# Score and maxima products of an attention kernel, two heads side by side in 64-row tiles

**Profile.** The page is one execution under the profiler, slowest core; times in us unless marked ns, Lnnn a source line. Parts: engine busy times, 40 slices in busy tenths (PEclk is TensorE's granted clock), DMA queues, the critical chain, the costliest instruction groups (busy, mean ns, idle before and its releaser), DMA issues.

```text
span 832.3 us, 13943 instructions; the slowest of 8 cores (823.0 to 832.3 us)
## 1 busy us (share of the span) xinstructions
PE 727.0 (87%) x4956; PEld 479.3 (58%) x4956; DVE 481.2 (58%) x1030; ACT 382.8 (46%) x750; POOL 129.1 (16%) x194
## 2 busy tenths in 40 slices
PE   3468699978999999989899996897998899999587
PEld 3345356546655566557676565774566465565385
DVE  4056497458777888876664233225834788882411
ACT  2105455712566776655845742121562046668310
POOL 6001111202112222231212202010101000000200
PEclk9879899999999999999899996998999589999779
DMA  9567644363558665558583137655453212222061
GB/s 198 134 179 207 173 123 108 72 175 84 170 150 211 168 180 160 138 136 247 153 220 96 39 111 224 207 157 135 142 109 77 85 32 73 56 52 80 7 189 65
DMA packets 85113, 110.74 MB, mean 133 GB/s; under 512 B 11677, under 2 KB 73790, under 8 KB 84470
## 3 DMA queue, kind: packets, MB, share of 16 engines
q1 hardware_dynamic: 83126, 109.59, 48.2%
q0 software_dynamic: 1920, 0.26, 0.2%
HBM read 69.12 MB, written 35.81 MB: 126 GB/s over the span
## 4 chain that ended last, share of the span: by engine, by line
PE 66%; DVE 11%; DMA 9%; SPq 8%; issue 3%; ACT 2%; POOL 1%; DVEq 0%; ACTq 0%; POOLq 0%
PE pr L1292 17%; PE po L1311 14%; PE pd L1278 12%; DVE mxC L1128 4%; DMA room<-parts 4%; DMA QS<-scr_q 3%; PE pf L1199 3%; PE pf L1218 2%; PE pf L1247 2%; PE pd L1258 2%; PE pf L1258 2%; PE pf L1226 2%; PE pd L1247 2%; SPq L827 2%; DVE mxS L1128 2%
## 5 line engine op out<-in xcount | busy, mean ns | idle before, releaser
L1012 ACT ACTIVATE ET<-pr 128x512 f32<-128x512 f32 (+1 forms) x510 | 276.8, 595 | 166.4 <-PE pr L1292 160.2
L1128 DVE TENSOR_REDUCE mxC<-pd 128x1 f32<-128x400 f32 (+1 forms) x480 | 244.7, 566 | 64.9 <-PE pd L1278 64.2
L1278 PE MATMUL pd<-KS,QS 128*128 128x400 f32 (+2 forms) x600 | 181.1, 403 | 51.7 <-DMA QS<-scr_q 27.1
L1292 PEld LDWEIGHTS pr<-QS,KS 128*128 128x128 f32 (+1 forms) x1020 | 137.6, 187 | 104.9 <-ACT ET L1012 61.9
L1292 PE MATMUL pr<-QS,KS 128*128 128x256 f32 (+1 forms) x1020 | 190.8, 309 | 0.7 <-ACT ET L1012 0.7
L1311 PE MATMUL po<-ET,V 128*32 128x256 f32 (+1 forms) x2040 | 163.8, 394 | 0.1
L1278 PEld LDWEIGHTS pd<-KS,QS 128*128 128x128 f32 x600 | 108.3, 202 | 79.2 <-issue 33.9
L1128 DVE TENSOR_REDUCE mxS<-pd 128x1 f32<-128x512 f32 x120 | 75.2, 678 | 36.3 <-PE pd L1278 35.8
L906 POOL DMA_DIRECT2D QS<-MT x60 | 33.5, 559 | 293.6 <-DVE MT L1146 293.6
L1311 PEld LDWEIGHTS po<-ET,V 128*32 128x32 f32 (+1 forms) x2040 | 39.9, 107 | 62.6 <-ACT ET L1012 28.6
L894 POOL TENSOR_TENSOR room<-raw,room 128x384 fp32r<-128x384 f32 x40 | 40.3, 1008 | 155.9 <-ACT room L945 155.8
(11 more groups left out here) (107 smaller groups left out, 666.8 us busy)
## 6 DMA issues: line engine op xcount, KB each, us to landing
room<-parts SPq DMA_DIRECT2D x60, 320.0 KB, 4.3
KS<-scr_k SPq DMA_DIRECT2D x90, 150.0 KB, 3.4
parts<-room SPq DMA_DIRECT2D x40, 256.0 KB, 2.4
raw<-ff_w_dram SPq DMA_DIRECT2D x40, 192.0 KB, 3.3
QS<-scr_q SPq DMA_DIRECT2D x60, 100.0 KB
scr_k<-split SPq DMA_DIRECT2D x12, 400.0 KB
scr_q<-split SPq DMA_DIRECT2D x36, 128.0 KB
KS<-scr_k SPq DMA_DIRECT2D x30, 150.8 KB, 3.1
```

Source lines behind the costliest of these rows:

```text
L1012: activation(ET[0:q.rows[k], s % 2, e, :], pr[job % PR][0:q.rows[k], :], ACT.Exp).then_inc(score_free, 1)
L1128: v.reduce_max(mx[q.kind][:, t, h, c:c + 1], pd[no % PD][:, 0:last - first], AX_X).then_inc(unit_free, 1)
L1278: mm(pd[no % PD][:, 0:last - first], queries[:, t * P:(t + 1) * P], keys, start=True, stop=True).then_inc(unit_ready, 1)
L1292: ins = mm(pr[job % PR][0:m, p * TQ:(p + 1) * TQ], keys, queries, start=True, stop=True)
```

**Timings so far.**

- median of 3 runs: 832.91 us (832.61 to 896.36)
- profiled execution, its own time: 834.15 us
- its span, slowest core: 832.3 us
- TensorE products / weight loads: 727.0 / 479.3 us busy
- VectorE / ScalarE / GpSimd: 481.2 / 382.8 / 129.1 us busy
- mean granted TensorE clock: 0.936 of full speed

**Task.**

```python
D, H, DH, CTX, FF_IN = 320, 20, 16, 192, 1280

def _attn(x, ctx, wq, wk, wv, wo, bo, heads):
    q, k, v = heads_of(x @ wq), heads_of(ctx @ wk), heads_of(ctx @ wv)   # (b, heads, rows, 16)
    sim = jnp.einsum('bhid,bhjd->bhij', q, k) * dh ** (-0.5)
    a = jax.nn.softmax(sim, axis=-1)
    out = jnp.einsum('bhij,bhjd->bhid', a, v)
    return out.transpose(0, 2, 1, 3).reshape(b, n, heads * dh) @ wo + bo

for layer in (0, 1):
    h1 = _ln(x, n1_g, n1_b)
    x = _attn(h1, h1, q1, k1, v1, o1_w, o1_b, 20) + x
    h2 = _ln(x, n2_g, n2_b)
    x = _attn(h2, context, q2, k2, v2, o2_w, o2_b, 20) + x
    h3 = _ln(x, n3_g, n3_b)
    a, g = jnp.split(h3 @ ff_w1 + ff_b1, 2, axis=-1)
    x = a * jax.nn.gelu(g, approximate=False) @ ff_w2 + ff_b2 + x
```

**Change tried.** The queries lose their zero-padded copy (`QS` has one plane for both heads of a pair), and a score or maxima product now reads only the 64 rows of its own head, in the upper or lower half of the array. The four score products of a step are issued with the two heads of a pair one behind the other, after one wait for the later of the two banks. Maxima products come in pairs of two heads, up to four in a slot: the first pair after the scores, the second after the weighing. Fills and units take their banks in turn from one pool of four, where a slot with units had given three to the units and one to the fills. The plan is made anew, with 0.20 in place of 0.44 for the scores of a step and up to four units in a slot.

```diff
@@ -62,6 +62,7 @@
 KEY_JOBS = [(c, n, cols) for c in range(KC) for n, cols in CHUNKS]
 
 
+EARLY_UNITS = 2
 STAGE = {"t1": KC, "t2": KC, "t3": KC, "q1": KC, "k1": KC, "q2": KC, "v1": HT, "o1": 2 * HT, "o2": 2 * HT,
          "d1": 1, "d2": 1, "tc": 2 * len(TC_CHUNKS), "k2": KC * len(CHUNKS), "v2a": len(VALUE_FILLS["v2a"]), "v2b": len(VALUE_FILLS["v2b"]),
          "g": FM, "a": FM, "ff2": HT}
@@ -193,11 +194,11 @@
               "q2": 0.14, "k2": 0.55}
 
 BEHIND = {"d1": 0.4, "d2": 0.4, "q1": 4.40, "k1": 2.00, "q2": 4.0, "k2": 1.90, "n1": 2.38, "n2": 4.22, "n3": 3.01}
-SCORES, WEIGH, UNIT, REDUCE, EXPONENTIALS = 0.44, 0.27, 0.00, 0.49, 0.94
+SCORES, WEIGH, UNIT, REDUCE, EXPONENTIALS = 0.20, 0.27, 0.00, 0.49, 0.94
 STAGED, MAXIMA, MOVED, DIVIDED = 4.5, 4.73, 2.10, 5.28
 LOADED_AT = {"x": 1.32, "ctx": 25.05}
 SHORT = ("t1", "t2", "t3", "tc")
-OPEN_LENGTH, MOST_UNITS = 1.6, 3
+OPEN_LENGTH, MOST_UNITS = 1.6, 4
 LATER, LEAD = 4, 0.19
 
 AFTER = {"k2a": 17, "k2b": 53, "k2c": 55, "v2a": 21, "v2b": 40}
@@ -340,9 +341,9 @@
                 part = q.units[unit_at[q.n]][0]
                 if max(staged.get((q.n, -1), 1e9), staged.get((q.n, part), 1e9)) > now:
                     break
-                slot.units.append((q.n, unit_at[q.n]))
-                unit_at[q.n] += 1
-                pe, dve = pe + UNIT, dve + REDUCE
+                slot.units += [(q.n, unit_at[q.n]), (q.n, unit_at[q.n] + 1)]
+                unit_at[q.n] += 2
+                pe, dve = pe + UNIT, dve + 2 * REDUCE
                 if unit_at[q.n] == len(q.units):
                     maxima[q.n] = now + dve + MAXIMA
                     put_due[q.n] = z + 1
@@ -448,26 +449,37 @@
 
 
 
-BANK, BANK_USE, OWNER_BEFORE, _owner, _used = {}, {}, {}, {}, [0] * (1 + PD)
-_unit = 0
+BANK, BANK_USE, UNIT_BANK, OWNER_BEFORE, _owner, _used = {}, {}, [], {}, {}, [0] * (1 + PD)
+_turn, _held, _uses = list(range(1 + PD)), set(), 0
+
+
+def next_bank(user):
+
+    bank = next(b for b in _turn if b not in _held)
+    _turn.remove(bank)
+    _turn.append(bank)
+    OWNER_BEFORE[user] = _owner.get(bank)
+    _owner[bank] = user
+    return bank
+
+
 for _slot in PLAN:
-    for _u in _slot.units:
-        _bank = 1 + _unit % PD
-        OWNER_BEFORE["unit", _unit] = _owner.get(_bank)
-        _owner[_bank] = ("unit", _unit)
-        _unit += 1
+    for _u in _slot.units[:EARLY_UNITS]:
+        UNIT_BANK.append(next_bank(("unit", len(UNIT_BANK))))
     for _p in _slot.places:
-        if _p[0] not in STAGE or _p[3]:
+        if _p[0] not in STAGE:
             continue
         _n = FILL[_p[:3]]
-
-        _open = not any(s.units for s in PLAN if any(o[:3] == _p[:3] for o in s.places)) and _slot.step is None
-        _bank = 1 + _n % PD if _open and _n % (PD + 1) else 0
-        BANK[_n] = _bank
-        OWNER_BEFORE["fill", _n] = _owner.get(_bank)
-        _owner[_bank] = ("fill", _n)
-        _used[_bank] += 1
-        BANK_USE[_n] = _used[_bank]
+        if not _p[3]:
+            BANK[_n] = next_bank(("fill", _n))
+            _used[BANK[_n]] += 1
+            BANK_USE[_n] = _used[BANK[_n]]
+        if last_piece(_p):
+            _held.discard(BANK[_n])
+        else:
+            _held.add(BANK[_n])
+    for _u in _slot.units[EARLY_UNITS:]:
+        UNIT_BANK.append(next_bank(("unit", len(UNIT_BANK))))
 assert sorted(BANK) == list(range(len(FILL)))
 
 
@@ -517,7 +529,7 @@
         cT = sb("cT", [CC, 2, JP])
         V = {"S": sb("V1", [P, TT * VROW + DH]), "C": sb("V2", [P, JT * VROW + DH])}
         KS = sb("KS", [P, 2, 2 * JP + 2 * T], F32R)
-        QS = sb("QS", [P, QUERY_SLOTS, 2, HG // 2, TQ], F32R)
+        QS = sb("QS", [P, QUERY_SLOTS, HG // 2, TQ], F32R)
         ET = sb("ET", [P, 2, 2, 2 * TQ])
         OU = sb("OU", [P, SUM_RING, TQ])
         DEN = {"S": sb("DEN1", [P, TQ]), "C": sb("DEN2", [P, TQ])}
@@ -641,11 +653,13 @@
             return scr[s, layer(s, i) if s[0] == "k" else i]
 
         def score_rows(q, h, n0, cols):
-            return KS[:, h // 2, q.at + n0:q.at + n0 + cols], QS[:, q.slot, h % 2, h // 2, :]
+
+            own = slice(ROWS * (h % 2), ROWS * (h % 2) + ROWS)
+            return KS[own, h // 2, q.at + n0:q.at + n0 + cols], QS[own, q.slot, h // 2, :]
 
         def own_queries(q, e, first, last):
 
-            return QS[ROWS * e + first:ROWS * e + last, q.slot, e, :, :]
+            return QS[ROWS * e + first:ROWS * e + last, q.slot, :, :]
 
         def values(q, k, m, h):
 
@@ -821,7 +835,7 @@
                              V["C"][0:ROWS - DATA, 0:columns].rearrange("r (o n) -> r o n", o=1).to_broadcast([ROWS - DATA, 2, columns])
                              ).then_inc(key_ones, 16)
             sp.wait_ge(queries_zero, 2)
-            zeros = QS[0:SCORE - DATA, 0, 0, 0, :].bitcast(F32).rearrange("r (o n) -> r o n", o=1)
+            zeros = QS[0:SCORE - DATA, 0, 0, :].bitcast(F32).rearrange("r (o n) -> r o n", o=1)
             for s in ("q1", "q2"):
                 for i in range(N):
                     sp.dma_start(scr[s, i][:, DATA:SCORE, :].rearrange("h r n -> r h n"),
@@ -1038,7 +1052,7 @@
             v = nc.vector
             v.memset(MS_flat[:, :].bitcast(F32), 0.0).then_inc(queries_zero, 1)
             v.memset(HS[m_last:P, 1, KC - 1, :].bitcast(F32), 0.0).then_inc(consts, 1)
-            v.memset(QS[:, :, :, :, :].bitcast(F32), 0.0).then_inc(queries_zero, 1)
+            v.memset(QS[:, :, :, :].bitcast(F32), 0.0).then_inc(queries_zero, 1)
             dve.wait_ge(consts, CONSTS)
             v.tensor_copy(identr[:, :], eye[:, :]).then_inc(identr_set, 1)
 
@@ -1125,7 +1139,7 @@
                 c, t, h = q.units[u]
                 first, last = q.parts[c]
                 dve.wait_ge(unit_ready, no + 1)
-                v.reduce_max(mx[q.kind][:, t, h, c:c + 1], pd[no % PD][:, 0:last - first], AX_X).then_inc(unit_free, 1)
+                v.reduce_max(mx[q.kind][:, t, h, c:c + 1], banks[UNIT_BANK[no]][:, 0:last - first], AX_X).then_inc(unit_free, 1)
                 if u == len(q.units) - 1:
                     minus_maxima(q, no)
 
@@ -1159,12 +1173,15 @@
 
             unit = 0
             for slot in PLAN:
-                for _ in slot.units:
+                for _ in slot.units[:EARLY_UNITS]:
                     reduce(unit)
                     unit += 1
                 for place in slot.places:
                     if last_piece(place):
                         beside(place)
+                for _ in slot.units[EARLY_UNITS:]:
+                    reduce(unit)
+                    unit += 1
                 for q in slot.inverts:
                     invert(q)
 
@@ -1260,7 +1277,8 @@
                 if last_piece(place):
                     ins.then_inc(fill_ready, 1)
 
-            def unit(no):
+            def unit_pair(no):
+
                 n, u = UNIT_ORDER[no]
                 q = GROUPS[n]
                 c, t, h = q.units[u]
@@ -1271,26 +1289,29 @@
                     pe.wait_ge(queries_in[q.slot], 32 * (q.uses + 1))
                 if (t, h) == (0, 0):
                     pe.wait_ge(keys_in[q.kind, q.at, c], 32 * (q.key_uses + 1))
-                gone = owner_gone("unit", no)
-                if gone:
-                    pe.wait_ge(*gone)
-                keys, queries = score_rows(q, h, first, last - first)
-                mm(pd[no % PD][:, 0:last - first], queries[:, t * P:(t + 1) * P], keys, start=True, stop=True
-                   ).then_inc(unit_ready, 1)
+                for e in range(2):
+                    gone = owner_gone("unit", no + e)
+                    if gone:
+                        pe.wait_ge(*gone)
+                for e in range(2):
+                    keys, queries = score_rows(q, h + e, first, last - first)
+                    mm(banks[UNIT_BANK[no + e]][:, 0:last - first], queries[:, t * P:(t + 1) * P], keys, start=True, stop=True
+                       ).then_inc(unit_ready, 1)
 
             def scores(s):
                 q, k = STEP[s]
                 m = q.rows[k]
                 if k == 0:
                     pe.wait_ge(max_in[q.n % 2], 32 * (q.n // 2 + 1))
-                for e in range(2):
-                    job = 2 * s + e
-                    if job >= PR:
-                        pe.wait_ge(score_free, job - PR + 1)
-                    for p in range(2):
+                if 2 * s + 1 >= PR:
+                    pe.wait_ge(score_free, 2 * s + 1 - PR + 1)
+                for p in range(2):
+                    for e in range(2):
+                        job = 2 * s + e
                         keys, queries = score_rows(q, 2 * p + e, k * P, m)
                         ins = mm(pr[job % PR][0:m, p * TQ:(p + 1) * TQ], keys, queries, start=True, stop=True)
-                    ins.then_inc(score_ready, 1)
+                        if p:
+                            ins.then_inc(score_ready, 1)
 
             def weigh(s):
                 q, k = STEP[s]
@@ -1316,14 +1337,17 @@
             for slot in PLAN:
                 if slot.step is not None:
```

(9 more changed lines are left out.)

**Predicted.** The prediction took TensorE to set the pace where the change acts, with VectorE a floor in the dense stretch. Gains of 12 + 12 + 11 + 15 = 50 us, less some 3 us, gave 47 us off 832: 786 us, range 762 to 816.

**Effect.** New time over old: 1.0415, so slower.

The changed kernel takes 872.94 us (median; 865.4 to 894.51) against 833.25 us before. The ratio is 1.0415, with a 95% interval of 1.0349 to 1.0481. The forecast was 786 us. Two of the four runs behind 872.94 us were slow ones, with a lower clock on one die, while every ratio in this document is of undisturbed runs alone, in which the changed kernel took 865.4 to 871.5 us, 867.6 us on average.

What follows compares the result with a forecast made beforehand.

Steps and rivals of the forecast that it cites:

- unchanged reductions and exponentials: VectorE's maxima reductions and ScalarE's exponentials keep their number; VectorE's 80.4 us of 100 are a floor in the dense stretch.
- a pair takes the time of one: On TensorE, two heads side by side would halve the products' 241 us at best, 120 us off.
- 24 us in the dense cross-attention of layer 0: From 240 to 340 us, 12 us gained above VectorE's floor and waits for pairs; as much in the next 100 us.
- 11 us in that of layer 1: From 700 to 780 us, TensorE busy 77.5 us and ScalarE 54.4: a gain of 11 us.
- 15 us elsewhere: From 60 to 240 and 600 to 700 us, where projections share TensorE: 15 us together from shorter products.
- the sum of 50 us of gain: Over the whole kernel, 12 + 12 + 11 + 15 = 50 us gained, before some 3 us off for waiting pairs.
- The way to the other side that the prediction named: On TensorE, weight loads don't overlap and pairs wait for two banks: products no shorter, about 840 us, not faster.
- the 3 us that the prediction took off for waiting pairs: Pairs that wait for two free banks at once cost some 3 us, leaving 47 of 50 us.
- about a microsecond: The common pool of four banks only takes away waits of about a microsecond.

**Why the prediction was wrong.**

The prediction was 786 us (762 to 816), faster; the kernel got slower, from 833.25 to 872.94 us in the medians; the ratio is 1.0415.

**The main cause is the new plan of the order of work, and the prediction put it at nothing.** It counted shorter products against unchanged reductions and exponentials, as if the slots stayed as they were. That step failed first. The change also lets the planner put four maxima products in a slot or none, where it put up to three, and takes the scores of a step as shorter (0.20 instead of 0.44). Everything of the change but this plan and what goes with it (the 64-row halves and the pool of four banks, on the old plan) takes 831.43 us, 0.4% less than the kernel before; the new plan and the pairs on top of that cost 4.6%. The plan on full rows with the same pool takes 874.21 us, 5.0% more than the kernel before, where the pool on the old plan takes 827.05 us, 0.8% less. On three banks the plan costs 11.4% (929.3 us).

The rise stands in the planner's own sum. `make_plan` returns the length that it expects from its assumed lengths: 692.7 us for the kernel before and 732.5 us for the changed one, 39.8 us more although it takes the scores as shorter. With up to four in a slot and 0.44 kept, it returns 741.2 us; with 0.20 and up to three, 685.8 us. So by its own numbers the four in a slot cost, and the 0.20 doesn't; no run on the chip has one without the other. The sum is no sure guide: with at most two in a slot and 0.20 it is 672.7 us, and that kernel took 868.14 us.

**Where the plan loses.** With the pool on full rows, the plan adds 18.4 us before the first cross-attention step (211.9 to 230.3) and 27.6 us in the cross-attention of layer 0 (276.5 to 304.1). In the cross-attention of layer 1, whose slots hold no projections but two at the end, it adds 0.3 us. With halves and pool it is the same picture: 12.1, 25.9 and 0.1 us. So four in a slot or none costs nothing in that last stretch once there are four banks; it costs in the stretches where most of the projections, their reductions and the landing of keys are woven in. Over the span, the slowest core of the plan with the pool is without a product for 17.3 us more (121.8 against 104.5) and its products are busy for 30.4 us more (749.9 against 719.5), although they are the same products. It spends 41 us more at the lower clock (146.8 against 105.8), in 18 spells where there were 9; half of those 41 us, some 20, is the most that the lower clock can explain of the 30, and the other 10 aren't explained. Which single place of the plan does most was not isolated. Two edits of it missed: assuming 8.5 us instead of 4.5 us until keys have landed took 878.69 us, and two maxima products in a slot took 868.14 us.

**The halves were read rightly as products and wrongly as time.** The prediction's condition, that a pair takes the time of one, came close: four score products went from 0.59 to 0.34 us. About 0.1 us for each change of the tile shape stays in that, which the prediction didn't count. It then counted 24 us in the dense cross-attention of layer 0, 11 us in that of layer 1 and 15 us elsewhere, all at the clock that the trace before had. On the old plan with the pool the halves give 7.6 us in the cross-attention of layer 1 (102.3 to 94.7) and 11.3 us in that of layer 0 (276.5 to 265.2). They lose 9.5 us before it (211.9 to 221.4) and 7.8 us between the two layers (177.5 to 185.3), where TensorE is at 1.2 GHz for longer: 81.9 us instead of 37.5, and 66.6 instead of 39.1. The granted clock of the kernel is 0.87 with halves and 0.94 without. On the old plan and banks the halves alone are 1.4% slower (846.68 us). With the pool they are about 0.4% slower (831.43 and 827.05 us), and on the new plan 0.3% faster, which is inside the noise. So the second step that failed is the sum of 50 us of gain: the mechanism was right, and the lower clock took the gain.

**How the halves hold the clock down.** From 180 to 220 us, with the same products in the same order from the same point, full rows have a granted clock of 0.97 and are busy for 35.4 us. Halves have 0.50 and are busy for 38.9 us. The stretch began slow for both, behind a wait for queries of 4.4 to 4.6 us. On all eight cores the spell at 1.2 GHz lasts 41.0 to 44.4 us with the halves alone and 3.4 to 10.2 us in the kernel before. The page "TensorE: Matmul & The Clock Gate" of the Trainium skill says, under "What's actually happening", that "the default state is throttled, and activity releases the throttle". The falls behind waits agree with it: in the changed kernel the clock goes from 1.00 to 0.50 behind a wait of 4.0 us for keys at 258.6 us. The stretch with halves doesn't: TensorE stays at the lower level although its records show it at work nearly throughout. Why the halves keep it there was not isolated.

**The way to the other side that the prediction named was not it.** It said that weight loads don't overlap with the other half and that pairs wait for two banks. The loads of a pair start within 0.02 us of each other (307.09 and 307.11 us in the changed kernel) and the products ran shorter. The version with pairs, the interleaved scores and the place behind the weighing is half a per cent faster than the one without (871.31 and 874.21 us, both on full rows and the new plan). So the 3 us that the prediction took off for waiting pairs don't show as a loss in this comparison.

**The pool was taken as worth "about a microsecond".** Alone it gives 0.8% (827.05 us), most of it between the layers (184.5 to 177.5 us). With the new plan it is worth far more: 929.3 us on three banks, 874.21 us on four. The reason shows in the steps of the plan on three banks: the fourth maxima product waits for VectorE to free a bank, the weighing and the next scores stand behind it, and a step takes 2.53 us, where one with three maxima products took 1.79 in the kernel before.

**What to carry to other kernels.**

When a diff touches the constants of a planner, compare the order that comes out, and the length that the planner itself expects, before weighing the instructions: here the order cost 4.6 to 5.8% once there were four banks, and the shorter products between a loss of 1.4% and a gain of 0.3%. In an in-order queue, a burst of products with one bank too few makes everything behind it wait for the slowest reader. When products get shorter in stretches that end in waits, price them at both clock levels, and count a gain in full only where the clock was full before and no wait starts.

**What the runs showed of the hardware.**

Products on 64 rows, two side by side, were issued in 0.27 us a pair and 0.34 us for a step's four, so the gain per product is real. Four of them take 0.24 us among products of their own tile shape, 0.34 us with one change of shape and 0.43 us with two (medians at full clock). At the same time the granted clock of the whole kernel went from 0.94 to 0.87 with halves on the old plan and from 0.92 to 0.86 on the new one. Once it had fallen to 1.2 GHz with halves, it stayed there for 40 us in which TensorE was busy for 38.9 us; with the same products on full rows the clock came back within 10.2 us on every core. More work raised it only a little: the scores computed twice took the clock from 0.86 to 0.88, and the ratio to the kernel before from 1.0415 to 1.0624.
